# An output weight copied to float16 in memory ahead of its load, and loaded from another queue

### What is the reference?

```python
q, k, v = proj(wq), proj(wk), proj(wv)
q = (q @ fq1_w.T + fq1_b) * (q @ fq2_w.T + fq2_b)
k = (k @ fk1_w.T + fk1_b) * (k @ fk2_w.T + fk2_b)
kv = cumsum(einsum('bhncd,bhnce->bhnde', kc, vc))      # over chunks of 64, shifted by one
o = qc @ kv + tril(qc @ kc.T) @ vc
o = o * rsqrt(mean(o * o) + EPS) * norm_w
x = layernorm(x + o @ wo.T)                            # the output weight is wo, 2048 x 2048
xq = activation_quant(rms_norm(x))
x = layernorm(x + (silu(xq @ sign(W_g).T) * (xq @ sign(W_u).T)) @ sign(W_d).T)
```

### What was edited?

A tensor `wo16` of float16 is set up in memory. During the last block GpSimd's queue copies the float32 weight into it in eight pieces, one behind the weight load of every even unit from 50 to 64. The seven `wop` loads go to the sync queue and read `wo16`: the first piece between the last K and the last V transpose, the others behind the last V transpose. GpSimd's first feed-forward load (`fload(0)`) waits for the last projection product alone, where before it stood behind all the `wop` loads.

```diff
+    wo16 = nc.dram_tensor("wo16", [128, H * D], F16, kind="Internal").ap()
...
@@ gpsimd, in the loop for n in range(3, NU), behind wload(n) and xload
-            for i, (k, c) in enumerate(WO_PIECES):
-                e.wait_ge(S["prod"], (7 * 70, 7 * 71, 7 * 71 + 1, 7 * 71 + 4, 7 * 71 + 5, 7 * 71 + 6,
-                                      7 * 72)[i])
-                if i == 6:
-                    e.wait_ge(S["f2"], 160)
-                    e.wait_ge(S["vtl0"], 256)
-                    e.wait_ge(S["vtl1"], 256)
-                e.dma_start(out=wo_piece[i][:, :],
-                            in_=W["woT"][:, k * D:(k + c) * D]).then_inc(S[f"wo{i}"], 16)
+                if 50 <= n < 66 and n % 2 == 0:
+
+                    cs = slice((n - 50) * 2048, (n - 48) * 2048)
+                    e.dma_start(out=wo16[:, cs], in_=W["woT"][:, cs]).then_inc(S["woc"], 16)
             def fload(m):
-                if m == 1 or m == 2:
+                if m == 0:
+                    e.wait_ge(S["prod"], 7 * NU)
+                elif m <= 2:
                     e.wait_ge(S["wou"], m)
@@ sync
+            def wo_load(i, done):
+
+                k, c = WO_PIECES[i]
+                e.wait_ge(S["prod"], done)
+                e.dma_start(out=wo_piece[i][:, :],
+                            in_=wo16[:, k * D:(k + c) * D]).then_inc(S[f"wo{i}"], 16)
+
             for pi in range(24):
                 ktrans(pi, 2 * pi)
                 vtrans(pi, 2 * pi + 1)
             for j in range(8):
                 ktrans(24 + j, 48 + 3 * j)
+                if j == 7:
+                    e.wait_ge(S["woc"], 128)
+                    wo_load(0, 7 * 70)
                 vtrans(24 + j, 49 + 3 * j)
+            for i in range(1, 7):
+                if i == 6:
+                    e.wait_ge(S["f2"], 160)
+                    e.wait_ge(S["vtl0"], 256)
+                    e.wait_ge(S["vtl1"], 256)
+                wo_load(i, (7 * 71, 7 * 71 + 1, 7 * 71 + 4, 7 * 71 + 5, 7 * 71 + 6, 7 * 72)[i - 1])
             for tt in range(8):
```

### Where does the old version spend its time?

How to read it: one execution, slowest core, us unless ns; L and a number is a source line. 1 busy time by engine, 2 the same in 40 slices (tenths; PEclk the granted TensorE clock), 3 DMA queues, 4 the chain that set the end, 5 groups by cost and what they waited for, 6 DMA issues and landing times.

```text
span 2453.7 us, 39067 instructions; the slowest of 8 cores (2425.7 to 2453.7 us)
## 1 busy us (share of the span) xinstructions
PE 2304.5 (94%) x12944; PEld 1228.4 (50%) x12944; DVE 1404.7 (57%) x2354; ACT 947.8 (39%) x1316; POOL 166.1 (7%) x268
## 2 busy tenths in 40 slices
PE   4879999999999999988969999999999999999993
PEld 1334444444444444433424655657466574756663
DVE  3334544454455565635645666667566675756677
ACT  0212222222223444424545445454544445444443
POOL 2000000000000000000330000000000000000000
PEclk9989999999999999998989999999999999999997
DMA  8998698789875656586344444444444444444443
GB/s 130 124 114 135 118 151 137 126 131 143 138 122 97 101 92 96 99 160 166 43 78 88 89 89 89 89 89 88 89 87 87 86 87 86 87 86 87 87 87 138
DMA packets 187135, 258.50 MB, mean 105 GB/s; under 512 B 154176, under 2 KB 154304, under 8 KB 162496
## 3 DMA queue, kind: packets, MB, share of 16 engines
q0 software_dynamic: 34624, 201.48, 47.8%
q1 hardware_dynamic: 152320, 54.54, 13.2%
HBM read 411.31 MB, written 8.39 MB: 171 GB/s over the span
## 4 chain that ended last, share of the span: by engine, by line
PE 89%; DMA 5%; DVE 2%; issue 1%; ACT 1%; POOL 1%; DVEq 0%; SPq 0%; ACTq 0%; POOLq 0%
PE ps L267 33%; PE ps L509 31%; PE ps L563 16%; PE ps L418 3%; DMA slot<-wqkv 3%; PE ps L296 2%; DMA vtm<-vfm 1%; PE ps L292 1%; PE ps L307 1%; DVE fbst L977 1%; DMA sgn<-wff 0%; POOL raw L1206 0%; PE ps L373 0%; DVE xsum L630 0%; PE ps L341 0%
## 5 line engine op out<-in xcount | busy, mean ns | idle before, releaser
L267 PE MATMUL ps<-raw,slot 128*128 128x512 f16 x2304 | 535.2, 381 | 22.6 <-DMA raw<-xT 22.5
L509 PE MATMUL ps<-raw,sgn 128*128 128x512 f16 x2048 | 464.3, 380 | 21.3 <-ACT sgn L1103 19.5
L1103 ACT ACTIVATE sgn<-sgn 128x1024 bf16<-128x1024 bf16 x384 | 386.3, 1048 | 173.3 <-DMA sgn<-wff 173.3
L267 PE MATMUL ps<-xsum,slot 128*128 128x512 f16 x1728 | 408.9, 382 | 14.9 <-DVE slot L595 8.2
L267 PEld LDWEIGHTS ps<-raw,slot 128*128 128x128 f16 x2304 | 221.4, 98 | 281.2 <-issue 32.0
L509 PE MATMUL ps<-xsum,sgn 128*128 128x512 f16 x1536 | 352.4, 379 | 1.1 <-ACT ptp L1154 1.1
L509 PEld LDWEIGHTS ps<-raw,sgn 128*128 128x128 bf16 x2048 | 200.5, 98 | 260.3 <-issue 24.6
L875 DVE TENSOR_TENSOR sgn<-sgn 128x1024 bf16<-128x1024 bf16 x380 | 260.0, 684 | 86.3 <-ACT sgn L1103 86.3
L955 DVE TENSOR_TENSOR acc<-ps,acc 128x512 f32<-128x512 f32 x448 | 291.4, 687 | 16.6 <-PE ps L563 13.2
L267 PEld LDWEIGHTS ps<-xsum,slot 128*128 128x128 f16 x1728 | 165.2, 98 | 209.7 <-issue 26.8
L509 PEld LDWEIGHTS ps<-xsum,sgn 128*128 128x128 bf16 x1536 | 150.2, 98 | 182.5 <-issue 1.5
(11 more groups left out here) (118 smaller groups left out, 1811.6 us busy)
## 6 DMA issues: line engine op xcount, KB each, us to landing
sgn<-wff POOLq DMA_DIRECT2D x96, 1024.0 KB, 8.6
slot<-wqkv POOLq DMA_DIRECT2D x72, 1024.0 KB, 9.2
raw<-xT POOLq DMA_DIRECT2D x64, 256.0 KB, 11.9
acc<-xres SPq DMA_DIRECT2D x8, 1024.0 KB, 11.1
out<-acc SPq DMA_DIRECT2D x8, 1024.0 KB, 3.9
wop<-woT POOLq DMA_DIRECT2D x5, 1024.0 KB, 15.0
wop<-woT POOLq DMA_DIRECT2D x2, 1536.0 KB, 12.6
ktm<-k SPq DMA_TRANSPOSE x32, 4.3
```

The lines of the kernel that those rows point to most:

```text
L267: m = e.matmul(PS[bank][:, :], s[:, so + k * 128:so + (k + 1) * 128], xm[:, k * 512:(k + 1) * 512], start=(k == 0 and FRESH[p]), stop=(k = ...
L509: mm = e.matmul(PS[bank][:, :], s[:, so + k * 128:so + (k + 1) * 128], xm[:, k * 512:(k + 1) * 512], start=(k == 0 and FRESH[p]), stop=(k ...
L1103: e.sign(t, t).then_inc(S["sg"], 1)
```

### How fast was the old version?

| what | value |
|---|---|
| time, median of 3 (lowest to highest) | 2454.99 us (2453.71 to 2455.22) |
| the profiled execution: its time; span of its slowest core, core 5 | 2455.23 us; 2453.7 us |
| spans of the other cores | 2425.7 to 2437.6 us |
| core 5, 860 to 1040 us: PE busy, DMA share | 179.95 us, 0.58 |
| core 5, 1040 to 1080 us: PE busy, DMA share | 38.80 us, 0.73 |
| core 5, 1080 to 1130 us: PE busy, DMA share, granted clock | 28.82 us, 0.79, 0.73 |
| core 5, 1260 to 2450 us: PE busy | 1152.33 us |
| loads `slot<-wqkv`, 2 MB of float32 to 1 MB of float16 each, issue to landing (median) | 9.2 us |
| loads `wop<-woT`, 2 MB of float32 to 1 MB of float16 each, issue to landing (median of 5; two more bring 1.5 MB) | 15.0 us |
| issue of the `wop` loads, first and last | 1048.5 us, 1099.9 us |

### Faster or slower?

The kernel now needs 1.2% more time.

| | before | after |
|---|---|---|
| time, median (lowest to highest), 4 runs each | 2454.35 us (2452.23 to 2455.22) | 2487.01 us (2474.06 to 2497.35) |
| ratio, 95% interval | | 1.0122 (1.0078 to 1.0167) |
| profiled execution: its time; span of its slowest core | 2455.23 us; 2453.7 us (core 5) | 2474.06 us; 2472.3 us (core 6) |
| start of the last projection product (to 0.2 us), cores 0 to 7 | 1048.7, 1050.4, 1049.1, 1050.5, 1049.0, 1075.5, 1047.4, 1051.8 us | 1088.1, 1076.8, 1093.6, 1080.5, 1081.5, 1102.2, 1102.5, 1075.4 us |
| from there to the first feed-forward product (the output stage) | 149.0 to 154.2 us | 139.3 to 142.9 us |

The change made the kernel slower, by 1.2%.

A forecast was written before the change was run, and what follows sets the result against it. The prediction took TensorE to set the time around the change, stalled by the last V transpose. It summed 2455.0 - 9.9 - 1.7 + 1 + 1 = 2445.4, about 2445 us, range 2439 to 2453 us.

The forecast's parts named there:

- The wait of TensorE for the last V transpose and the low clock behind it: Output stage: with the casting loads gone, the transpose lands in about 8 to 12 us, saving 9.9 and 1.7 us.
- The weight pieces would come in time: Output stage: pieces start from about 1060 us, needed from 1080 us; one may come a little late, 1 us allowed.
- The earlier first feed-forward load would gain nothing: Start of the feed-forward layer: no gain, since GpSimd's sums still wait for the transposed activations.
- A V transpose beside a copy and a weight load would land in about 21 us: Last block: 12.1 + 9.2 us to landing, inside the 25.3 us available; 1 us allowed in all.
- the unlikely way to slower: Last block: three V transposes starting with copies take 34.9 us each, TensorE waits about 10 us thrice, 2473 us; slower 0.09.
- Core 5 would stay the slowest: Whole kernel: all cores have the stall, and core 5, slowest by 16 us for other reasons, keeps that place.

### Why was the prediction wrong?

I had forecast 2445 us; it was 2487 us. The main cause is the copies of the output weight to memory, four of which start at the moment of a V transpose: the V and K transposes and the projection weights' loads in flight with them land late, and the last projection product starts 24 to 55 us later. With the copies alone added to the kernel before it took 2499.93 and 2508.13 us (ratio 1.0196), and the median core 2470 us in place of 2433: they are the whole loss. With the same bytes copied beside six of the V transposes the ratio was 1.0193 (1.0118 to 1.0267), with the same bytes 15 us later 0.9962 (0.9909 to 1.0014).

- The wait of TensorE for the last V transpose and the low clock behind it would go, 9.9 and 1.7 us. Right in mechanism and about right in size: the transpose landed in 8.3 us where it had taken 34.9, the wait went, and the output stage became 9.1 us shorter on core 5 and up to 14.8 us on the others.
- The weight pieces would come in time, with 1 us allowed. About right: 0.5 to 4.2 us of waits for them on the eight cores, 1.3 us on the slowest.
- The earlier first feed-forward load would gain nothing. Nothing contradicts it: from the first feed-forward product to the end it is 1226.5 to 1230.0 us, after 1227.1 to 1233.0 us.
- A V transpose beside a copy and a weight load would land in about 21 us, inside the 25.3 us that the kernel has to spare, 1 us allowed for all eight copies. This is the step that failed. I had added the copy's own time to the transpose's, as if the two queues were served one behind the other. Measured were one to three V transposes of 28 us or more on each core, the longest 38.3 to 70.7 us. About 21 us held at the last of the four meetings only (15.0 to 20.7 us); at the first all eight cores had 29.8 to 70.7 us. That first one, the last V transpose of the block before, I had not counted: I had three meetings. A row of the kernel before had given the warning: its last V transpose took 34.9 us beside casting loads (34.9 to 40.2 on the eight cores). I had put that down to 16 MB of traffic and made of its repetition only the unlikely way to slower, with 2473 us. That the profiled execution took 2474.06 us is in part luck: I had three waits of about 10 us for V transposes, and its slowest core had two of 27.3 us in all and 29.5 us for weight loads beside them; the other executions took 2485 us and more.
- I had looked for the cost in V transposes alone. The projection weights' loads were held up as well, and VectorE waited 24.0 us for one on core 6. So were the K transposes, which the forecast had left out: 22.9 to 61.6 us at the longest on each core, after at most 4.9.
- Core 5 would stay the slowest, by 16 us, for other reasons. Wrong: the slowest was core 6, 2, 3 and 0 in the four runs. Core 5 had owed its place to an early delay that this execution did not have, so its last projection product came only 26.7 us later than before (1102.2 us after 1075.5); against the other cores of before (1047.4 to 1051.8 us) it is over 50 us. A delay of another length on each core counts at its longest: the median core of the changed kernel took 2453.0 us, the slowest 2474 to 2497 us.

What the runs leave open is what happens inside the DMA engines. From 741 to 751 us on core 6 of the changed kernel the DMA view has (for each queue its packets, MB and share of the 16 engines' time; q0 has the weight loads and copies, q1 the transposes)

```profile
DMA packets 490, 1.81 MB, mean 181 GB/s; under 512 B 278, under 2 KB 278, under 8 KB 278
...
q0 software_dynamic: 236, 1.73, 82.8%
q1 hardware_dynamic: 253, 0.06, 15.0%
```

That is about one packet of the transpose for one of the copies and loads. Of the 236, some 212 are of 8 KB (490 less 278), at 0.62 us each (0.828 x 160 us / 212). The Trainium skill, page "DMA: Bandwidth & Descriptors", section "Queues, rings and completion order", says that each DMA engine goes round-robin between the queues it has work for, a packet at a time. The counts of these 10 us fit that rule, 253 to 236; those of 745 to 755 us, 541 to 232, are not one for one, and the view does not name the engines, so it shows no more. And turns alone don't explain 40 to 70 us: with copies in packets of 2 KB the kernel was nearly as slow (2472.01 and 2493.35 us). From 755 to 770 us the same view has

```profile
DMA packets 639, 0.40 MB, mean 26 GB/s; under 512 B 609, under 2 KB 609, under 8 KB 609
...
q1 hardware_dynamic: 602, 0.15, 124.3%
q0 software_dynamic: 37, 0.25, 7.8%
```

Of q0 only some 30 packets of 8 KB (639 less 609) come in these 15 us, the work of one or two engines (0.078 x 240 us = 19 us). The time now lies in the transpose's own small packets, 0.50 us each (1.243 x 240 us / 602), where they took 0.1 us from 741 to 751 us (0.150 x 160 us / 253). What they waited for was not settled. Nor was it whether a copy without a weight load beside it would do the same, or why in the changed kernel the first meeting was dear on every core and the last on none.

### What carries over to other kernels?

A bulk transfer moved off one critical stretch must be placed by what is in flight at its new place, not by the mean DMA share there: list the transposes and loads that have a deadline, and start the bulk just after one has landed, with room to drain before the next. Where a row shows a transfer slowed beyond any sum of sizes, price a second such meeting by that row, not by adding up durations, and count every meeting. Where the slowest of eight cores is the time, a delay that varies from core to core costs its longest.

### What did the runs show of the hardware?

- What a casting transfer costs a DMA transpose depends on the place. Beside one weight load the V transposes of before (700 to 1035 us) landed in at most 13.2 us on every core, and the last one, beside the loads of the output weight, in 34.9 to 40.2 us. With a copy beside the weight load it was 29.8 to 70.7 us at the first meeting of the changed kernel on all eight cores, and 15.0 to 20.7 us at the last.
- With many of the long ones go 8 KB packets that took over 3 us, up to 16 us, where the median is 0.62 us. In the records of the DMA engines from 160 us on there is no such packet on any core of the kernel before, and one, of 3.04 us, with the copies 15 us after the V transposes; there are some on all eight cores of the changed kernel and on six of eight with the copies beside the V transposes. But the other two, cores 1 and 3, had V transposes of 30.3 to 32.4 us without any, so such packets are not the whole of it.
- The kernel before has the same event early. Core 5 had such packets between 80 and 160 us and lost there what set it apart. Its waits from 120 to 1140 us have

```profile
DVE slot L595 <- DMA slot<-wqkv: 24.4, 2, 24.1
```

  and in the executions beside the experiments single cores of the kernel before took 2447 to 2469 us where the rest took 2424 to 2443 us; whether it was the same event there, no trace shows. From 80 to 160 us core 5 loads the activations of the next block beside weight loads and transposes. No run tried to take this event away.
- With the copies 15 us after the V transposes the output stage took 141.5 to 145.9 us, with the four coinciding copies held back until the V transpose had landed 137.2 to 139.0 us. Why was not looked into.
